# One input of VectorE's counting and attention operations in PSUM; the last four node groups gated as two, one and one

### What does this kernel compute?

```python
x = x + conv(ln_c(x))                  # 16 x 32 x 32 x 128: 1x1, 3x3 and 1x1 convolutions
t = to_tokens(x)                       # M = 16384 tokens of 128 channels, each a node
t = t + ffn(ln_t(t))

# ffn: edge_index 2 x 524288, HEADS = EXPERTS = 4
h = (x_flat @ W_gat).reshape(M, HEADS, NUM_EXPERTS)
e = leaky_relu(a_src[src] + a_dst[dst], negative_slope=0.2)
e_max = segment_max(e, dst, num_segments=M)
ee = exp(e - e_max[dst])
denom = segment_sum(ee, dst, num_segments=M)
alpha = ee / (denom[dst] + 1e-16)
agg = segment_sum(h[src] * alpha[:, :, None], dst, num_segments=M) + b_gat
scores = layernorm(agg, ln_gamma, ln_beta).reshape(M, HEADS, NUM_EXPERTS).mean(1)
topk_s, topk_i = top_k(scores, 2)
w = softmax(topk_s)
for ei in range(NUM_EXPERTS):
    g = where(topk_i == ei, w, 0.0).sum(-1)
    out = out + g[..., None] * (gelu(x @ W1[ei] + b1[ei]) @ W2[ei] + b2[ei])
```

### What does the change do?

The thresholds, the attention's a_dst and run_max, the mask of unused slots and the exponentials (written by ScalarE out of place) move from SBUF to PSUM, into banks that the stage leaves free; two small copies bring the thresholds and a_dst there. The super-groups are now a list: seven of four groups, then [28, 29], [30] and [31]. Gating and sums work on as many nodes as the super-group has.

```diff
@@ -90,8 +90,8 @@
 NODES = 4
 NODE_GROUPS = P // NODES
 RING = 4
-SUPERS = NODE_GROUPS // RING
 WIDE = RING * NODES
+SUPERS = [list(range(n, n + RING)) for n in range(0, NODE_GROUPS - RING, RING)] + [[28, 29], [30], [31]]
 TERMS = SLOTS + 1
 PASSES = LISTS * NODE_GROUPS
 NEG = -1e30
@@ -167,7 +167,7 @@
         def node4(arena, at):
             return arena[:, at:at + P * HEADS].rearrange("p (l g) -> p l g", g=HEADS)
 
-        a_dst, run_max, denom = (node4(XG, P * WIDTH + i * P * HEADS) for i in range(3))
+        a_dst_in, denom = (node4(XG, P * WIDTH + i * P * HEADS) for i in range(2))
         agg = ARENA_Y[:, 0:P * HE].rearrange("p (l f) -> p l f", f=HE)
         tmp16 = KA[:, 0:P * HE].rearrange("p (l f) -> p l f", f=HE)
         tmp_a, tmp_b = node4(KA, P * HE), node4(KA, P * HE + P * HEADS)
@@ -178,9 +178,7 @@
         ye_in = [XT[:, k * TPC * CHUNK:(k + 1) * TPC * CHUNK] for k in range(RING)]
         work = KB[:, LROW:]
         e_buf = work[:, 0:NODES * TERMS * HEADS]
-        exps = e_buf.rearrange("p (c k g) -> p c k g", c=NODES, g=HEADS)
-
-        unused = work[:, 400:400 + NODES * SLOTS].rearrange("p (c k) -> p c k", k=SLOTS)
+        terms = e_buf.rearrange("p (c k g) -> p c k g", c=NODES, g=HEADS)
         g4 = [work[:, 496 + WIDE * i:496 + WIDE * (i + 1)] for i in range(3)]
         den_g, score_g, weight_g, gate_g = (work[:, 544 + 4 * WIDE * i:544 + 4 * WIDE * (i + 1)].rearrange(
             "p (c x) -> p c x", c=WIDE) for i in range(4))
@@ -254,7 +252,13 @@
         hidden_out = ps("hidden_out", [P, 2, CHUNK])
         PF = [hidden_out[:, i, :] for i in range(2)]
         H = MB[0][:, 0:2 * P].rearrange("p (g l) -> p g l", l=P)
-        PO = MB[1]
+        PO = TA[1]
+        limits_p = MB[1][:, 0:2 * P]
+
+        a_dst, run_max = (k[:, :].rearrange("p (l g) -> p l g", g=HEADS) for k in MB)
+        exp_out = TA[0][:, 0:NODES * TERMS * HEADS]
+        exps = exp_out.rearrange("p (c k g) -> p c k g", c=NODES, g=HEADS)
+        unused = TA[1][:, 0:NODES * SLOTS].rearrange("p (c k) -> p c k", k=SLOTS)
 
         def conv_out(i):
             return hidden_out if i % 2 else Z
...
@@ -877,36 +881,37 @@
             act.activation(tmp_b, tmp_b, ACT.Exp).then_inc(S["init_exps"], 1)
             with act.Fori(0, extra_list_steps(act)) as i:
                 act.wait_ge(S["extra_e_ready"], i + 1)
-                act.activation(e_buf, e_buf, ACT.Exp).then_inc(S["extra_e_exp"], 1)
-
-            def store_results(sg):
-                for k in range(RING):
-                    act.wait_ge(tail_done[k], sg + 1)
-                    act.dma_start(out_chunks[sg * RING + k], tail_x[k]).then_inc(tail_out[k], 16)
+                act.activation(exp_out, e_buf, ACT.Exp).then_inc(S["extra_e_exp"], 1)
+
+            def store_results(groups):
+                for n in groups:
+                    k = n % RING
+                    act.wait_ge(tail_done[k], n // RING + 1)
+                    act.dma_start(out_chunks[n], tail_x[k]).then_inc(tail_out[k], 16)
 
             def attention(n):
                 act.wait_ge(S["e_ready"], n + 1)
-                act.activation(e_buf, e_buf, ACT.Exp).then_inc(S["e_exp"], 1)
+                act.activation(exp_out, e_buf, ACT.Exp).then_inc(S["e_exp"], 1)
 
             feed_forward(1)
-            for sg in range(SUPERS):
-                for k in range(0, RING, 2):
-                    chunk = next(chunks, None)
-                    if chunk is not None:
+            for sg, groups in enumerate(SUPERS):
+                wide = len(groups) * NODES
+                for n in groups:
+                    chunk = next(chunks, None) if n % 2 == 0 else chunk
+                    if chunk is not None and n % 2 == 0:
                         hidden(chunk)
-                    attention(sg * RING + k)
-                    if sg and k == 0:
-                        store_results(sg - 1)
-                    if chunk is not None:
+                    attention(n)
+                    if sg and n == groups[0]:
+                        store_results(SUPERS[sg - 1])
+                    if chunk is not None and n % 2 == 0:
                         outputs(chunk)
-                    attention(sg * RING + k + 1)
                 act.wait_ge(S["score_var"], sg + 1)
-                act.activation(g4[0], g4[0], ACT.Sqrt).then_inc(S["score_std"], 1)
+                act.activation(g4[0][:, 0:wide], g4[0][:, 0:wide], ACT.Sqrt).then_inc(S["score_std"], 1)
                 act.wait_ge(S["logits_ready"], sg + 1)
-                act.activation(weight_g, weight_g, ACT.Exp).then_inc(S["logits_exp"], 1)
-            store_results(SUPERS - 1)
+                act.activation(weight_g[:, 0:wide, :], weight_g[:, 0:wide, :], ACT.Exp).then_inc(S["logits_exp"], 1)
+            store_results(SUPERS[-1])
             for k in range(RING):
-                act.wait_ge(tail_out[k], 16 * SUPERS)
+                act.wait_ge(tail_out[k], 16 * (NODE_GROUPS // RING))
 
 
         @block.vector
@@ -1155,6 +1160,7 @@
             totals()
             link(cp(iota_f[:, :], iota_i[:, :]))
             link(ts(thresholds[:, :].bitcast(I32), win_i[:, :], SRC_BITS, None, ALU.logical_shift_left))
+            link(cp(limits_p, thresholds[:, :]))
             shared = lambda ap: ap.rearrange("p (c j) -> p c j", j=SHARE)
 
             def sources(a):
@@ -1227,7 +1233,7 @@
                         cols = slice(WIN_COLS * SHARE * b, WIN_COLS * SHARE * (b + 1))
                         shape = [P, PAIR_J, WIN_COLS, WINDOW]
                         for j in range(0, SHARE, PAIR_J):
-                            limits = shared(thresholds[:, cols])[:, :, j:j + PAIR_J].rearrange("p c j -> p j c")
+                            limits = shared(limits_p[:, cols])[:, :, j:j + PAIR_J].rearrange("p c j -> p j c")
                             window_link(tt(below, bc(windows[b % WIN_BUFS], 1, shape), bc(limits, 3, shape), ALU.is_lt))
                             window_link(red(found[:, :, j:j + PAIR_J].rearrange("p c j -> p j c"), below, AX.X, ALU.add))
                         dve.sem_inc(windows_counted[a], 1)
@@ -1254,6 +1260,7 @@
 
 
             dve.wait_ge(S["nodes_in"], 48)
+            link(cp(a_dst, a_dst_in))
             link(tt(tmp_a, node_rows[:, :, 0:HEADS], a_dst, ALU.add))
             link(tt(tmp_b, bc(last_row[:, 0:HEADS], 1, [P, P, HEADS]), a_dst, ALU.add))
             link(stt(tmp_a, tmp_a, 0.2, tmp_a, ALU.mult, ALU.max))
...
@@ -1342,15 +1349,15 @@
 
             def scores(rows, cols, then, settle=lambda: None):
 
-                e = exps[:, :, 0:SLOTS, :]
-                ts(exps[:, :, SLOTS, :], run_max[:, cols, :], 0.0, None, ALU.add)
+                e = terms[:, :, 0:SLOTS, :]
+                ts(terms[:, :, SLOTS, :], run_max[:, cols, :], 0.0, None, ALU.add)
                 ts(rows[:, :, SLOTS, HEADS:], agg[:, cols, :], 0.0, None, ALU.add)
                 then(tt(e, rows[:, :, 0:SLOTS, 0:HEADS], bc(a_dst[:, cols, :], 2, by_slot), ALU.add))
                 then(stt(e, e, 0.2, e, ALU.mult, ALU.max))
                 then(stt(e, bc(unused, 3, by_slot), NEG, e, ALU.mult, ALU.add))
                 settle()
-                then(red(run_max[:, cols, :], exps.rearrange("p c k g -> p c g k"), AX.X, ALU.max))
-                return tt(exps, exps, bc(run_max[:, cols, :], 2, [P, NODES, TERMS, HEADS]), ALU.subtract)
+                then(red(run_max[:, cols, :], terms.rearrange("p c k g -> p c g k"), AX.X, ALU.max))
+                return tt(terms, terms, bc(run_max[:, cols, :], 2, [P, NODES, TERMS, HEADS]), ALU.subtract)
 
             def sums(rows, cols, then, settle=lambda: None):
 
@@ -1388,8 +1395,8 @@
                 assert done[0] == EXTRA_OPS, done
 
             dve.sem_inc(S["init_done"], 1)
-            for sg in range(SUPERS):
-                for n in range(sg * RING, (sg + 1) * RING):
+            for sg, groups in enumerate(SUPERS):
+                for n in groups:
                     h, cols = n % 2, slice(n * NODES, (n + 1) * NODES)
                     tt(unused, bc(slot_iota[:, :], 1, [P, NODES, SLOTS]),
                        bc(degree_t[:, cols], 2, [P, NODES, SLOTS]), ALU.is_ge)
@@ -1400,54 +1407,58 @@
                     dve.wait_ge(slots_used[h], n // 2 + 1)
 
 
-                cols = slice(sg * WIDE, (sg + 1) * WIDE)
-                per_head = [P, WIDE, HEADS, EXPERTS]
+                wide = len(groups) * NODES
+                cols = slice(groups[0] * NODES, groups[0] * NODES + wide)
+                per_head = [P, wide, HEADS, EXPERTS]
                 heads = lambda ap: ap.rearrange("p c (g x) -> p c g x", g=HEADS)
-                par = lambda k: bc(gat_par[:, k, :], 1, [P, WIDE, HE])
-                per_node = lambda ap, width: bc(ap, 2, [P, WIDE, width])
-                mean, top, total = g4
-                link(ts(den_g, denom[:, cols, :], 1e-16, None, ALU.add))
-                link(dve.reciprocal(den_g, den_g))
```

(84 more changed lines are left out.)

### Where does the old version spend its time?

How to read it: one execution, slowest core, us unless ns; L and a number is a source line. 1 busy time by engine, 2 the same in 40 slices (tenths; PEclk the granted TensorE clock), 3 DMA queues, 4 the chain that set the end, 5 groups by cost and what they waited for, 6 DMA issues and landing times. The chain is left out here.

```text
span 2848.9 us, 19310 instructions
## 1 busy us (share of the span) xinstructions
PE 1380.4 (48%) x6406; PEld 753.7 (26%) x6406; DVE 1939.1 (68%) x2972; ACT 675.9 (24%) x1125; POOL 1417.8 (50%) x1282
## 2 busy tenths in 40 slices
PE   2757578388387799950002370000074555455640
PEld 0225126125323555520001240000042332233320
DVE  4992884795686509999998724940137648765877
ACT  3412442431441333310001120000032313232320
POOL 1000000000000178878778777877677777777772
PEclk9965685595586599975556675555586776777765
DMA  9803101301301422220111214151243454345534
GB/s 359 338 0 36 30 1 30 35 1 30 35 16 30 51 73 77 72 47 12 14 14 44 70 46 40 18 36 15 27 126 111 160 170 153 89 157 172 156 93 124
DMA packets 192961, 221.38 MB, mean 78 GB/s; under 512 B 82202, under 2 KB 167838, under 8 KB 179294
## 3 DMA queue, kind: packets, MB, share of 16 engines
q1 hardware_dynamic: 104094, 119.66, 14.3%
q0 software_dynamic: 45888, 52.77, 10.3%
q10 hardware_dynamic: 42880, 47.73, 5.6%
HBM read 107.01 MB, written 106.76 MB: 75 GB/s over the span
## 5 line engine op out<-in xcount | busy, mean ns | idle before, releaser
L478 POOL DMA_INDIRECT KC<-node_dram,KB x1024 | 1142.1, 1115 | 439.7 <-issue 317.7
L680 PE MATMUL hidden_out<-XT,W 128*128 128x512 f32 x512 | 277.4, 682 | 658.3 <-ACT ARENA_A L831 657.5
L335 POOL DMA_DIRECT2D KB<-KA x8 | 4.1, 522 | 800.7 <-DVEq L1070 800.7
L680 PEld LDWEIGHTS hidden_out<-XT,W 128*128 128x128 f32 x512 | 95.8, 215 | 817.7 <-ACT ARENA_A L831 783.5
L688 PEld LDWEIGHTS Z<-W,ARENA_A 128*128 128x128 f32 x2048 | 272.2, 214 | 112.7 <-issue 112.7
L688 PE MATMUL Z<-W,ARENA_A 128*128 128x128 f32 x2048 | 298.2, 306 | 0.0
L831 ACT ACTIVATE ARENA_A<-hidden_out,b1c 128x512 f32<-128x512 f32 x256 | 174.1, 687 | 443.8 <-issue 309.3
L685 PE MATMUL Z<-b2r,ones 1*128 1x512 f32 x256 | 163.4, 721 | 147.7 <-ACT ARENA_D L839 122.8
L1028 DVE TENSOR_TENSOR KC<-KA 128x1024 f32<-128x1024 f32 (+1 forms) x196 | 199.4, 1018 | 4.9
L1029 DVE TENSOR_TENSOR KC<-KA 128x1024 f32<-128x1024 f32 (+1 forms) x196 | 198.5, 1013 | 0.0
L1231 DVE TENSOR_TENSOR KA<-XG,thresholds 128x3072 bf16<-128x3072 f32 x24 | 80.6, 3358 | 157.5 <-DMA XG<-keys_dram,win_i 156.7
(11 more groups left out here) (293 smaller groups left out, 2160.6 us busy)
## 6 DMA issues: line engine op xcount, KB each, us to landing
payload<-XT SPq DMA_DIRECT2D x2, 20480.0 KB
ye_dram<-ARENA_D ACTq DMA_DIRECT2D x32, 1024.0 KB, 4.2
XT<-ye_dram SPq DMA_DIRECT2D x32, 1024.0 KB, 12.2
KC<-node_dram,KB POOLq DMA_INDIRECT x1024
payload<-KC SPq DMA_DIRECT2D x132, 80.0 KB, 1.7
x_dram<-XG SPq DMA_DIRECT2D x4, 2048.0 KB, 8.7
XG<-x_dram SPq DMA_DIRECT2D x32, 256.0 KB, 9.1
out_dram<-XG ACTq DMA_DIRECT2D x32, 256.0 KB, 3.2
```

The source lines that it names most:

```text
L478: pool.indirect_dma_start(row_buf[0][h][:, t, :], None, node_dram, bass.IndirectOffsetOnAxis(ap=KB[:, col:col + 1].bitcast(I32), axis=0)). ...
L680: pe.matmul(PF[m % 2][:, :], W1[:, m // 2, (m % 2) * P:(m % 2) * P + P], XT[:, n * CHUNK:(n + 1) * CHUNK], start=True, stop=True).then_inc ...
```

### How fast was the old version?

| | us |
|---|---|
| time before, median of 3 (2850.57 to 2858.71) | 2852.92 |
| the profiled execution | 2850.96 |
| its span | 2848.9 |
| GpSimd busy, over the span | 1417.8 |
| VectorE busy, over the span | 1939.1 |
| VectorE waiting for windows of keys (L1231), in two waits | 156.7 |
| 1700 to 1760 us: VectorE busy (3 instructions) | 9.10 |
| 2440 to 2560 us: GpSimd busy (91 instructions) | 92.28 |
| 2790 to 2849 us: GpSimd busy (5 instructions) | 5.68 |
| 2790 to 2849 us: VectorE busy (115 instructions) | 46.07 |

### Faster or slower?

The edit saved 3.2% of the run time.

The kernel takes 2761.8 us after the change (median of 4 runs, 2759.88 to 2767.25) against 2852.34 us before beside it (4 runs): a ratio of 0.9682, 95% interval 0.9662 to 0.9702, or 90.5 us less. The profiled execution took 2767.25 us and its span is 2765.5 us.

The account below looks back on a forecast made before the run. GpSimd's queue of indirect gathers, from about 1060 to 2790 us, was taken to set the end, VectorE's tail following. 2853 - 73 (counting) - 28 (attention), tail 0, gave 2752 us; the forecast said 2756 us, range 2736 to 2790.

Parts of the forecast that it names:

- Counting: 73 us forecast: Both counting searches: thresholds in PSUM remove GpSimd's holds at comparisons, 2 x 12 x 3.03 us = 73 us less.
- 12 holds of 3.03 us: Per search, 12 of 16 comparisons bring time; each makes a gather take 3.98 us, 3.03 us more.
- the four beside the first batch of windows: Each search: four holds bring nothing, as the fourth batch of windows waits for the first batch's count.
- the forecast's 2.16 us of idle before the fourth batch: Counting searches: GpSimd's wait for the first batch's count already ends in an idle of 2.16 us.
- Attention: 28 us forecast: Attention from 1900 us on: some 28 us of gather time over 0.945 us should go.
- 50 us of holds: Attention: 501 row gathers averaging 1.033 us and 128 slot gathers at 0.99 us, 50 us over 0.945 us.
- some 15 us that would stay: Attention: about 15 us left to gating, expert sums and operations that keep two SBUF inputs.
- Tail: 0 forecast: Kernel's end: splitting the last super-group's gating and sums changes the time by 0, give or take 4 us.
- two further gates: Tail: the split last super-group needs two more gates, costing some 12 us.
- VectorE's 14 us of idle: Tail: gates of groups 28 to 30 fall into this idle and push the groups back.
- told as 97: Whole kernel: the terms sum to 2752 us, but the time said was 2756 us, range 2736 to 2790.

### Why was the prediction right, and where it wasn't?

**The main cause.** The kernel got faster because VectorE's comparisons and most of its attention operations no longer have two SBUF tensor inputs and so no longer hold up GpSimd's indirect gathers, and GpSimd's queue of gathers sets when the kernel ends. A gather that met one of the 3.36 us comparisons took 3.98 us in place of 0.95 us; with the thresholds in PSUM the comparison takes 3.35 us and no gather beside it is held. With the thresholds alone in PSUM the kernel took 69.4 us less; with the attention's operands alone 31.6 us less. VectorE's own work didn't shrink (1939.1 us busy before, 1939.6 us after). In the attention alone VectorE did get faster, by 9.5 us in 33 reductions; but there GpSimd's gathers became 37.9 us shorter and its waits for VectorE longer, so a faster VectorE is not what brought the time either. That is read from the trace; no run moved the exponentials alone.

That a second SBUF input is what holds GpSimd was read from two operations side by side: the reduction of one SBUF input, of the same length, let gathers pass. In the counting the change moved only an input of the comparison, and the hold was gone. The gathers read their indices from SBUF. The Trainium skill says the same in "SBUF — State Buffer", section "Who interferes with whom": "A DVE instruction with two SBUF inputs contends with a GpSimd instruction that reads SBUF". By that rule the comparisons no longer hold the gathers once their thresholds are in PSUM; the trace agrees, with 24 gathers of 3.97 to 3.99 us before and none after.

**Counting: 73 us forecast, 66.8 us by the trace, 69.4 us by the run with that part alone.** The forecast took 12 holds of 3.03 us in each of two searches, 36.4 us, and left out the four beside the first batch of windows, because the fourth batch waits for the first batch's count anyway. Moving the thresholds for the first batch alone brought 4.4 us (interval 0.6 to 7), not 24, while GpSimd's idle in front of the fourth batch grew from 2.16 to 14.44 us in the second search: those holds are paid back as a wait.

The first search's stretch became 36.2 us shorter (145.4 to 109.2 us), and that it met the 36.4 us so closely is partly luck. One hold in each batch is only 2.1 to 2.8 us long, because its gather starts later in the comparison, so the twelve make 33.8 us; and the forecast's 2.16 us of idle before the fourth batch is the second search's alone. In the first search GpSimd came to the fourth batch after the count was there; its idle there grew by 9.3 us, to 9.59 us, where the first batch's holds had taken 11.1 us, so 1.8 us of these were a gain too.

In the second search's stretch 30.6 us of the 36.4 arrived. Its twelve holds made 34.4 us. The idle before the fourth batch grew by 13.7 us, 2.3 us more than the 11.4 us of holds taken off, as VectorE's first comparison now starts two gathers later in GpSimd's queue. And the waits for stores of rows grew by 1.8 us in all: one of 4.63 us is new, one of 2.79 us is gone. GpSimd's timeline before, then after:

```profile
1875.76 0.94 POOL L478 DMA_INDIRECT KC<-node_dram,KB  x1 [2.79 <-DMA payload<-KC]
```

```profile
1856.63 0.94 POOL L482 DMA_INDIRECT KC<-node_dram,KB  x1 [4.63 <-DMA payload<-KC]
```

These shares were read from the traces and not tested by a run.

**Attention: 28 us forecast.** It was 30.8 us by the trace and 31.6 us by the run with that part alone, but the steps to the 28 us don't hold as well as the number. The forecast put 50 us of holds and some 15 us that would stay; that leaves 35 us, and the 7 us down to 28 had no reason given. After the change the gathers of the 32 groups exceed 0.945 us each by 7.1 us in all, where it was 45.0 us, so what stayed was half of the 15 us. Of the 37.9 us less, some 6 us went into longer waits of GpSimd, most of it for VectorE's use of the slot buffers (10.1 us where it was 4.6 us); the forecast had no term for these waits. The two misses nearly cancel, which is luck.

**Tail: 0 forecast, +7 us measured. This is the step that failed.** The forecast said that two further gates, the gating done once more for groups 28 and 29 and once more for group 30, cost some 12 us and that the gates of groups 28 to 30 fall into VectorE's 14 us of idle, "0, give or take 4". The cost was right: one gate of 10.6 us became three of 8.2, 6.7 and 6.7 us, 11.0 us more. The idle was not to be had. Before, VectorE's idle lay in front of groups 30 and 31:

```profile
2794.28 0.17 DVE L1346 TENSOR_SCALAR KB<-XG 128x16 f32<-128x16 f32 x1 [12.04 <-DMA KA<-payload,slot_idx]
...
2807.10 0.17 DVE L1346 TENSOR_SCALAR KB<-XG 128x16 f32<-128x16 f32 x1 [2.52 <-DMA KC<-payload,slot_idx]
```

Here is VectorE's timeline in the changed kernel's tail, from the end of group 29's attention on:

```profile
2687.81 3.15 DVE L1370 TENSOR_REDUCE ARENA_Y<-KC 128x64 f32<-128x1600 f32 x1
2690.99 0.18 DVE L1419 TENSOR_SCALAR KB<-XG 128x32 f32<-128x32 f32 x1
...
2699.02 0.19 DVE L1452 TENSOR_TENSOR KB<-KB 128x32 f32<-128x32 f32 x1
...
2710.59 4.67 DVE L1460 SCALAR_TENSOR_TENSOR XG<-XT,KB,XG 128x128 f32<-128x128 f32 x16 [11.38 <-DMA XT<-ye_dram]
2715.67 4.66 DVE L1460 SCALAR_TENSOR_TENSOR XG<-XT,KB,XG 128x128 f32<-128x128 f32 x16 [0.41 <-DMA XT<-ye_dram]
...
2720.42 0.17 DVE L1353 TENSOR_SCALAR KB<-MB 128x16 f32<-128x16 f32 x1
...
2736.84 4.67 DVE L1460 SCALAR_TENSOR_TENSOR XG<-XT,KB,XG 128x128 f32<-128x128 f32 x16
...
2758.02 4.67 DVE L1460 SCALAR_TENSOR_TENSOR XG<-XT,KB,XG 128x128 f32<-128x128 f32 x16
```

and SyncE's queue at that time:

```profile
2702.03 0.33 SPq L410 DMA_DIRECT2D payload<-KC  x1
2702.46 0.38 SPq L445 DMA_DIRECT2D XG<-x_dram  x1
2702.90 0.53 SPq L446 DMA_DIRECT2D XT<-ye_dram  x1
```

The gate of groups 28 and 29 does lie in the former idle, but it is ready at 2699.2 us, and the experts' outputs that its sums need are loaded only from 2702.46 us on: SyncE issues these loads after the stores of rows for group 30, as it did before. VectorE waits 11.38 + 0.41 us, where it had waited 12.04 + 2.52 us for slots before. So the idle shrank by only 2.8 us, the sums of 28 and 29 came in front of group 30, and group 30 began at 2720.4 us, 11.3 us after the last gather was issued. The balance is 11.0 us of gates less 2.8 us of idle, less some 0.6 us of faster operations in groups 30 and 31: 7.6 us from the end of group 29's attention, or 6.7 us counted from the last gather. The split by itself made the kernel 7.3 us slower (ratio 1.0022, 1.001 to 1.0035), and with the last four groups gated as one again in the changed kernel the tail, from the last gather to the end, was 48.6 us in place of 56.4 us. That the split lengthens the tail is shown by these two runs; that the late loads are why is read from the timelines, as no run issued the loads earlier.

**The sum.** 73 + 28 + 0 us was forecast as a gain of 101 us, told as 97; it is 90.5 us. The counting brought 6 us less than forecast and the tail cost 7 us, less the 3 us that the attention brought beyond its forecast.

### What carries over to other kernels?

Where GpSimd issues indirect gathers back to back, look at how long single gathers take in the timeline and at which VectorE operation stands beside the long ones; here one of two tensor inputs in PSUM freed the gathers at no cost to VectorE (3.36 us for the comparison before, 3.35 us after). Count only the holds behind which GpSimd doesn't wait for VectorE anyway. Before cutting a tail stage into pieces to fill an idle, check when the inputs of the first piece arrive: here its loads stood behind stores in a queue, and every further piece paid the fixed cost of its small operations.

### What did the runs show of the hardware that was not expected?

A hold lasts until VectorE's operation ends, and not for its length. All 32 gathers held by a comparison ended 0.81 to 0.82 us after that comparison's end, wherever between 0.2 and 1.2 us into it they had started. GpSimd's and VectorE's timelines before:

```profile
1751.77 3.23 POOL L512 DMA_INDIRECT XG<-keys_dram,win_i  x1 [0.30 <-issue]
```

```profile
1750.83 3.36 DVE L1231 TENSOR_TENSOR KA<-XG,thresholds 128x3072 bf16<-128x3072 f32 x1 [92.99 <-DMA XG<-keys_dram,win_i]
```

Two tensor inputs in SBUF are not the only thing that holds a gather. The sort multiplies 128x2048 values by one value per partition, an operation of one tensor input that takes 1.28 to 1.39 us. Eleven gathers that started at it or inside it, in the kernel before as in the one after, took 1.40 to 1.56 us. VectorE's timeline after, then GpSimd's:

```profile
1348.73 1.29 DVE L1086 TENSOR_SCALAR KA<-KC,signs 128x2048 f32<-128x2048 f32 x1
```

```profile
1348.68 1.46 POOL L482 DMA_INDIRECT KC<-node_dram,KB  x1 [0.30 <-issue]
```

The reduction over the exponentials (128x400 f32 to 128x16, an element every four values) takes 0.57 us from PSUM in the three kernels with the attention's part and 0.86 us on average from SBUF in the four without it. VectorE's timeline after, then before:

```profile
2747.66 0.57 DVE L1369 TENSOR_REDUCE XG<-TA 128x16 f32<-128x400 f32 x1
```

```profile
2813.19 0.85 DVE L1362 TENSOR_REDUCE XG<-KB 128x16 f32<-128x400 f32 x1
```

The other reduction of that shape still reads SBUF and stays at 0.86 us (28.6 us for 33). Reads at a stride of 16 bytes were the slow ones in SBUF: an operation over 400 values in a row takes 0.57 us there, and in the gating a reduction of 256 values in a row takes 0.42 us, one of 256 values at this stride 0.60 us. The Trainium skill, "SBUF — State Buffer", section "Door 1: The DMA port swizzle", puts SBUF's lines at 16 bytes, with a penalty for each access that crosses to a new one; the 0.85 us agree with that, and that the same access pattern is faster in PSUM is what these runs add.
